# Memory attention with compact memory matrices and outputs summed in PSUM, and a gated stage whose clamp comes after the SiLU

### Which function is being tuned?

```python
# memory attention: 16 heads of 64, segments of 32 tokens, scanned one after the other
def step(carry, inp):
    mem, z = carry                                   # 64x64 and 64 for each sequence and head
    q_s, k_s, v_s, qn_s, kn_s = inp                  # q_s, k_s turned by rope, qn_s, kn_s not
    scores = where(mask, einsum('bhnd,bhmd->bhnm', q_s, k_s) * SCALE, -inf)
    sdpa = einsum('bhnm,bhmd->bhnd', softmax(scores), v_s)
    sq = elu(qn_s) + 1
    mem_out = (sq @ mem) / (sq @ z + 1e-06)
    out = beta * mem_out + (1.0 - beta) * sdpa
    sk = elu(kn_s) + 1
    prev_v = (sk @ mem) / (sk @ z)
    mem = mem + sk.T @ (v_s - prev_v)
    z = z + sk.sum(axis=2)
    return ((mem, z), out)
# then out @ w_out

# gated expert: g and l are each a product of two linear maps of the token
g = minimum(h[..., ::2], 7.0); l = clip(h[..., 1::2], -7.0, 7.0)
a = g * sigmoid(1.702 * g) * (l + 1.0)
```

### What was edited?

In the memory attention the two heads of a pair share 128 rows and 65 columns of memory: one head's state is on rows 0 to 63, the other's on rows 64 to 127, and each head is recalled by its own matmul on its 64 rows. The token-major key features are no longer projected and passed through ELU a second time: TensorE transposes the feature-major ones and ScalarE copies them. The exponentials are multiplied by (1 - beta)/sum before they are transposed, and the memory's part and the softmax's part of the output are accumulated, transposed, in the same PSUM region. Feature and value buffers are single, the loop body is one tile instead of two, and the order of the work on each engine is changed. In the gated stage the clamp of g at 7 becomes a minimum on the SiLU's result, in one operation with the product by the routing weight. Core of the diff:

```diff
 # gated_stage, VectorE (and ScalarE reads prod_g instead of g)
-                    dve.wait_ge(s.pg_ready, step + 1)
-                    wait(dve, s.sig_ready, step - 1)
-                    nc.vector.tensor_scalar(buf.g[b][:, :], buf.prod_g[:, :], 7.0, None, ALU.min).then_inc(s.g_ready, 1)
...
-                nc.vector.scalar_tensor_tensor(out=buf.gl[:, :], in0=buf.l[b][:, :], scalar=1.0, in1=buf.sig[b][:, :],
-                                               op0=ALU.add, op1=ALU.mult).then_inc(s.gl_ready, 1)
...
-                nc.vector.tensor_tensor(buf.a[b][:, :], buf.gl[:, :], cw_wide[p][:, e - 1, :], ALU.mult).then_inc(s.a_ready, 1)
+                if e == 0:
+                    nc.vector.tensor_scalar(buf.gw[:, :], buf.sig[b][:, :], GATE_TOP, None, ALU.min).then_inc(s.gw_ready, 1)
+                else:
...
+                    nc.vector.scalar_tensor_tensor(out=buf.gw[:, :], in0=buf.sig[b][:, :], scalar=GATE_TOP, in1=cw_wide[p][:, e - 1, :],
+                                                   op0=ALU.min, op1=ALU.mult).then_inc(s.gw_ready, 1)
...
+                nc.vector.scalar_tensor_tensor(out=buf.a[b][:, :], in0=buf.l[b][:, :], scalar=1.0, in1=buf.gw[:, :],
+                                               op0=ALU.add, op1=ALU.mult).then_inc(s.a_ready, 1)
 # memory_attention_stage, TensorE
-        mem = sb("mem", [P, BATCH, PAIRS, 2 * AUG])
+        mem = sb("mem", [P, BATCH, PAIRS, AUG])
...
+            def turn_phi(w, more):
...
+                for half in range(2):
+                    pe.wait_ge(s.v_copied, at(w, 2, half + 1))
+                    for k in range(4):
+                        last = nc.tensor.transpose(front_ps[2 * half][:, k * P:(k + 1) * P], phi_kT[:, 4 * half + k, :], c.ident[:, :])
+                    last.then_inc(s.phik_full, 1)
...
                 for k in range(4):
...
+                    for r in range(2):
+                        for b, seg in enumerate(segs):
+                            last = nc.tensor.matmul(back_ps[seg, 2 * half + r, k * AUG:(k + 1) * AUG], phiT[rows[r], 4 * half + k, seg],
+                                                    mem[rows[r], b, 4 * half + k, :], start=True, stop=True, skip_group_check=True)
...
+            def answers(w):
...
+                pe.wait_ge(s.mem_done, at(w, 2, 2))
+                wait_alone(pe, s.pT_ready, w + 1, s.passed)
                 for k in range(PAIRS):
-                    last = nc.tensor.transpose(back_ps[:, k // 4, (k % 4) * P:(k % 4 + 1) * P], o_sum[:, k * P:(k + 1) * P], c.ident[:, :])
+                    for b, seg in enumerate(segs):
+                        nc.tensor.matmul(back_ps[:, b, k * SEG:(k + 1) * SEG], o[seg, k * P:(k + 1) * P], c.ident[seg, seg],
+                                         start=(k == 0), stop=False, skip_group_check=True)
+                for k in range(PAIRS):
+                    for r in range(2):
+                        h = 2 * k + r
+                        for b, seg in enumerate(segs):
+                            last = nc.tensor.matmul(back_ps[rows[r], b, k * SEG:(k + 1) * SEG], v[seg, h * DH:(h + 1) * DH], eT[seg, h, :],
+                                                    start=False, stop=True, skip_group_check=True)
...
+            def tile(w):
                 more = not (isinstance(w, int) and w == TILES - 1)
...
+                recall_k(w)
+                turn_phi(w, more)
+                recall_q(w, 0)
                 if more:
...
+                    fill_q(w + 1, 0)
+                recall_q(w, 1)
                 if more:
...
+                    fill_q(w + 1, 1)
+                additions(w, 0)
                 if more:
...
+                    fill_k(w + 1, 0)
+                additions(w, 1)
+                if more:
+                    fill_k(w + 1, 1)
+                answers(w)
                 if more:
                     fill_v(w + 1)
...
+                project(w)
                 if more:
                     scores(w + 1)
 # ScalarE: copy_phi(w) copies the turned features; copy_v(w + 1) comes after back(w)
 # GpSimd: the sum of o and local is gone
-                pool.wait_ge(s.local_ready, w + 1)
-                nc.gpsimd.tensor_tensor(o_sum[:, :], o[:, :], local[p][:, :], ALU.add).then_inc(s.o_sum_ready, 1)
 # VectorE: front_local and the third front_phi are gone
+                nc.vector.tensor_tensor(e_sb[:, :, :], e_sb[:, :, :], srec[:, :].unsqueeze(2).broadcast_to([P, HEADS, SEG]),
+                                        ALU.mult).then_inc(s.soft_step, 1)
...
-                for r in range(2):
-                    part = mem[DH * r:DH * (r + 1), :, 4 * half:4 * half + 4, AUG * r:AUG * (r + 1)]
-                    last = nc.vector.tensor_tensor(part, part, back_ps[DH * r:DH * (r + 1), :, 0:4 * AUG].rearrange("p b (c e) -> p b c e", e=AUG), ALU.add)
-                last.then_inc(s.mem_done, 1)
+                part = mem[:, :, 4 * half:4 * half + 4, :]
+                nc.vector.tensor_tensor(part, part, back_ps[:, :, 0:4 * AUG].rearrange("p b (c e) -> p b c e", e=AUG), ALU.add).then_inc(s.mem_done, 1)
...
+                softmax_1(w)
+                back_u(w, 0)
+                back_u(w, 1)
+                softmax_2(w)
+                back_o(w, 0)
+                back_o(w, 1)
+                if more:
+                    front_rope(w + 1, 0)
+                back_mem(w, 0)
                 if norm:
                     norm_1(w + 2)
...
+                back_mem(w, 1)
                 if norm:
                     norm_2(w + 2)
                 if more:
...
+                    front_phi(w + 1, 0)
                     front_rope(w + 1, 1)
...
                 if norm:
                     norm_3(w + 2)
                 if more:
...
+                    front_phi(w + 1, 1)
                 back_x(w)
```

More of the change, by code:

```diff
@@ L2 @@
 from contextlib import ExitStack
+import math
 import numpy as np
@@ L304, in gated_stage @@
         buf.t3 = {h: sb(f"t3{h}", [P, BLOCK]) for h in "gl"}
-        buf.prod_g = sb("prod_g", [P, BLOCK])
+        buf.prod_g = [sb(f"prod_g{i}", [P, BLOCK]) for i in range(2)]
         buf.prod_l = [sb(f"prod_l{i}", [P, BLOCK]) for i in range(2)]
-        buf.g = [sb(f"g{i}", [P, BLOCK]) for i in range(2)]
         buf.l = [sb(f"l{i}", [P, BLOCK]) for i in range(2)]
+        buf.gw = sb("gw", [P, BLOCK])
         buf.sig = [sb(f"sig{i}", [P, BLOCK]) for i in range(2)]
-        buf.gl = sb("gl", [P, BLOCK])
         buf.a = [sb(f"a{i}", [P, BLOCK]) for i in range(2)]
@@ L801, with in_tiles @@
 BACKS = 8
[L802 to L813, removed]
+SOFT_STEPS = 5
+def in_tiles(eng, one_tile):
+    one_tile(0)
+    with eng.Fori(1, TILES - 2) as w:
+        one_tile(w)
+    one_tile(TILES - 2)
+    one_tile(TILES - 1)
 def memory_attention_stage(nc, K, io):
@@ L842, in memory_attention_stage @@
         expo = [sb(f"expo{i}", [P, INNER]) for i in range(2)]
[L843 to L847, removed]
+        phi_qT, phi_kT = sb("phi_qT", [P, PAIRS, P]), sb("phi_kT", [P, PAIRS, P])
+        phi_k, v = sb("phi_k", [P, INNER]), sb("v", [P, INNER])
         s_sb, e_sb, eT = (sb(n, [P, HEADS, SEG]) for n in ("scores", "exps", "expsT"))
@@ L863, in memory_attention_stage @@
         halves = lambda ap: ap.rearrange("p (c r) d -> p r c d", r=2)
+        segs = [slice(SEG * b, SEG * (b + 1)) for b in range(BATCH)]
+        rows = [slice(DH * r, DH * (r + 1)) for r in range(2)]
         LOADS = 9
@@ L910, in fill_k_tokens, with fill_q @@
-            def fill_k_tokens(f, halves=(0, 1)):
-                for half in halves:
-                    pe.wait_ge(s.k_copied, at(f, 2, half + 1))
[L913 to L918, removed]
+            def fill_q(f, half):
+                if half == 0:
+                    pe.wait_ge(s.xnT_ready, f + 1)
+                wait(pe, s.phik_copied, at(f, 2, half - 1))
+                fill(2 * half, w_qkv, 512 * half, s.q_full)
+                wait(pe, s.scores_read, f)
+                fill(2 * half + 1, w_rot, 512 * half, s.q_full)
@@ new lines, in fill_k, with fill_v @@
+            def fill_k(f, half):
+                pe.wait_ge(s.q_copied, at(f, 2, half + 1))
+                fill(2 * half, w_qkv, INNER + 512 * half, s.k_full)
+                pe.wait_ge(s.rot_done, at(f, 4, half + 1))
+                fill(2 * half + 1, w_rot, INNER + 512 * half, s.k_full)
+            def fill_v(f):
+                for half in range(2):
+                    column = 2 * INNER + 512 * half
+                    pe.wait_ge(s.k_copied, at(f, 2, half + 1))
+                    nc.tensor.matmul(front_ps[2 * half][:, :], xnT[:, :], w_qkv[:, column:column + 512], start=True, stop=True).then_inc(s.v_full, 1)
@@ L920, in scores @@
+            def turn_phi(w, more):
+                if more:
+                    pe.wait_ge(s.xnT_ready, w + 2)
+                for half in range(2):
+                    pe.wait_ge(s.v_copied, at(w, 2, half + 1))
+                    for k in range(4):
```

(152 more changed lines are left out.)

120 lines of the change are left out of this document (33 added, 87 removed).

### What did one profiled run look like?

How to read it: one execution, slowest core, us unless ns; L and a number is a source line. 1 busy time by engine, 2 the same in 40 slices (tenths; PEclk the granted TensorE clock), 3 DMA queues, 4 the chain that set the end, 5 groups by cost and what they waited for, 6 DMA issues and landing times. The chain is left out here.

```text
span 3671.6 us, 79255 instructions
## 1 busy us (share of the span) xinstructions
PE 2866.9 (78%) x30810; PEld 2204.1 (60%) x30810; DVE 2879.5 (78%) x5143; ACT 1844.7 (50%) x2607; POOL 1039.0 (28%) x724
## 2 busy tenths in 40 slices
PE   6999677787777777799889999655666555599998
PEld 5777565676566665677767777543222233377776
DVE  6998777877877877788877887367999877578786
ACT  3554333333333333355466666225888645366665
POOL 1221444434434444122122322153000122023232
PEclk8999899888988999899989999566555578699999
DMA  3111000000000000211120010100000000021011
GB/s 103 47 46 49 24 3 3 2 3 2 2 3 2 3 3 3 59 53 47 47 81 32 38 46 23 27 0 0 0 0 0 0 2 0 1 81 47 23 46 46
DMA packets 47751, 91.53 MB, mean 25 GB/s; under 512 B 12833, under 2 KB 36594, under 8 KB 39154
## 3 DMA queue, kind: packets, MB, share of 16 engines
q1 hardware_dynamic: 44944, 87.45, 6.9%
q10 hardware_dynamic: 2530, 0.03, 0.0%
HBM read 84.84 MB, written 2.62 MB: 24 GB/s over the span
## 5 line engine op out<-in xcount | busy, mean ns | idle before, releaser
L669 ACT ACTIVATE s_a<-s_ps_h,w_be 128x512 f32<-128x512 f32 x576 | 374.0, 684 | 153.3 <-PE s_ps_h L606 153.0
L709 POOL TENSOR_TENSOR s_acc<-s_acc,s_weighted 128x512 f32<-128x512 f32 x128 | 193.1, 1508 | 613.1 <-DVE s_weighted L756 613.1
L737 DVE TENSOR_TENSOR s_a_lo<-s_a,s_a_hi 128x1024 fp32r<-128x1024 f32 x144 | 192.6, 1337 | 152.3 <-ACT s_a_hi L673 151.2
L1801 DVE CUSTOM_DVE_ANT_0 be_logs<-be_joint,be_logs 128x1024 f32<-128x1024 f32 x256 | 293.4, 1228 | 7.6 <-ACT be_logs L1774 7.6
L1774 ACT ACTIVATE be_logs<-be_joint,b_tiny 128x1024 f32<-128x1024 f32 x256 | 281.1, 1117 | 10.0 <-PE be_joint L1744 3.4
L1744 PE MATMUL be_joint<-be_partsT_k,be_partsT_q 64*128 64x512 f32 x512 | 193.7, 761 | 95.3 <-DVE be_sums L1801 91.8
L604 PE MATMUL s_ps_h<-s_x_hi,s_w_hi 128*128 128x512 f32 x576 | 237.0, 411 | 17.4 <-ACT s_a L669 15.9
L445 POOL TENSOR_SCALAR g_l<-g_prod_l 128x512 f32<-128x512 f32 x144 | 102.8, 714 | 469.4 <-DVE g_prod_l L504 455.5
L605 PE MATMUL s_ps_h<-s_x_lo,s_w_hi 128*128 128x512 f32 x576 | 228.4, 397 | 0.0
L606 PE MATMUL s_ps_h<-s_x_hi,s_w_lo 128*128 128x512 f32 x576 | 227.9, 396 | 0.0
L578 PE MATMUL s_ps_y<-s_a_hi,s_w_hi 128*128 128x512 f32 x576 | 224.4, 390 | 0.0
(11 more groups left out here) (352 smaller groups left out, 7945.6 us busy)
## 6 DMA issues: line engine op xcount, KB each, us to landing
g_cw_wide<-g_cw_rows SPq DMA_DIRECT2D x32, 1024.0 KB, 5.6
s_cw_wide<-s_cw_rows SPq DMA_DIRECT2D x32, 1024.0 KB, 5.7
w_raw<-L_ffn_We SPq DMA_DIRECT2D x32, 256.0 KB, 5.1
ld_natural<-L_ffn_w SPq DMA_DIRECT2D x2, 1024.0 KB
X<-L_attn_x SPq DMA_DIRECT2D x4, 512.0 KB, 10.5
out<-X SPq DMA_DIRECT2D x4, 512.0 KB, 7.3
m_w_qkv<-L_attn_w_qkv SPq DMA_DIRECT2D x1, 1536.0 KB, 6.8
w_raw<-L_ffn_Ws SPq DMA_DIRECT2D x4, 256.0 KB, 3.0
```

What stands on the lines that cost most here:

```text
L669: nc.scalar.activation(a[:, k, :], ps_h[k][:, :], ACT.Silu, bias=w.be1[:, ORDER[e], k:k + 1]).then_inc(s.a_ready[k], 1)
L709: nc.gpsimd.tensor_tensor(acc[p][:, :], acc[p][:, :], weighted[e % 2][:, :], ALU.add).then_inc(s.acc_ready, 1)
L1801: nc.vector.tensor_tensor_reduce(out=flat, in0=joint_ps[k % DEPTH][:, :, :].rearrange("p a j -> p (a j)"), in1=flat, scale=1.0, scalar=0.0 ...
```

### How long did it take before?

| what | before |
| --- | --- |
| median of 3 runs | 3661.81 us |
| profiled execution | 3673.5 us, span 3671.6 us, mean granted clock 0.862 |
| busy in the span | TensorE 2866.9 us (78%), VectorE 2879.5 (78%), ScalarE 1844.7 (50%), GpSimd 1039.0 (28%) |
| gated stage, first call | first expert step at 46.6 us |
| memory attention | first X update at 433.8 us, last at 1491.5 us |
| 900 us inside it | VectorE busy 712.48 us, ScalarE 305.42, GpSimd 391.49 |

### What happened to the run time?

Run time went down by 7.9%.

The kernel after the change takes 3373.59 us (median of 4 runs, 3372.47 to 3378.75) against 3661.3 us before (median of 4 runs): a ratio of 0.9215, with a 95% interval of 0.9199 to 0.9231.

What follows compares the result with a forecast made beforehand. VectorE was taken to carry the memory attention's chain: 5.3 plus 3.7 less 4.4 us, net 4.6 us a tile, 147 us over 32 tiles. With 13 us from the gated stages, 3662 minus 160 gave about 3500 us, range 3425 to 3580.

Steps and rivals of the forecast that it cites:

- the 4.4 us a tile: Memory attention: charge for a longer tail, value fill and scores serial around the projection, and TensorE's loop restart every tile.
- a restart on TensorE: Memory attention loop: every tile pays the loop's restart instead of every second one; part of the 4.4 us charged.
- VectorE carries the chain of a tile: Memory attention: VectorE, busy 712 of 900 us, sets the tile's time; its one large wait is 5.5 us a tile.
- VectorE loses 5.3 us a tile: Memory attention: updates, key feature, local products and 1 us of GpSimd-related time go, scaling of exponentials adds about 0.7 us.
- the wait for GpSimd: Memory attention: VectorE operations far longer than their size run beside GpSimd; rope products stay, so only 1 us counted saved.
- The tail grows and next-tile work moves into it: Memory attention: 4.4 us a tile charged, against about 3.7 us of next-tile VectorE operations moved into its waiting time.
- The gated stage gives 13 us: Gated stage: one VectorE operation less a step, but TensorE busy 214.7 of 227 us; 13 us expected from both stages.
- The clash of single buffers: Memory attention: each tile waits for the one before; 2 us more a tile, about 3725 us; chance of slower 0.07.

### Why was the prediction right about the direction and wrong about the size?

The kernel became faster, by 288 us where 160 us were forecast: 8.18 us a tile of the memory attention (34.12 to 25.94) where 4.6 were forecast. The step that failed is the 4.4 us a tile that the forecast charged against the gain. In it the loop of one tile is a cost, because every tile would pay a restart on TensorE that had been paid in every second one, and the sum has no term for the instructions that a loop brings in anew.

The runs showed a gain in its place, and it is the main cause of what the forecast missed. In the memory attention the body of two tiles was loaded anew in every trip, 2.34 MB for 26 tiles, and TensorE stood idle for up to 3 us where it waited for nothing that the profile shows; the body of one tile brought in nothing between 457 and 1150 us. With two tiles put back into the loop of the new kernel, and nothing else, the time rose from 3373.6 to 3507.9 us and a tile from 25.94 to 30.27 us, while VectorE's work in it stayed at 20.1 us; the stage's mean granted clock fell from 0.98 to 0.86. A check from the other side agrees: with the loops of both kernels replaced by 32 tiles in a row, so that neither keeps anything, they differ by 4.04 us a tile; as they were, they differ by 8.18 us. So some 4.1 to 4.3 us a tile, about 130 us of the 288, come from which instructions stay loaded. The signs stood in the trace of before: the 2.34 MB, and 67 us of such idle time on TensorE in 900 us.

With the loop of two tiles kept, the change takes 3507.9 us, within 8 us of the 3500 that were forecast. That nearness is luck in part, as errors of both signs cancel in it.

Point by point:

- VectorE carries the chain of a tile, so its work counts: right. With each memory update split into two again, 2.46 us a tile more, the new kernel took 3442.1 us, 2.09 us a tile more; VectorE's wait for the update fell by some 0.6 us a tile, so a part of the added work went into a wait that was there.
- VectorE loses 5.3 us a tile: too small, it lost 6.9 us (27.0 to 20.1). The term that was mis-sized is the wait for GpSimd, counted at 1 us. With the 128x8 product by beta folded into another operation, and nothing else, the kernel before took 3600.2 us against 3668.0 us, 2.02 us a tile less. The product by (1 - beta) fell from 1159 to 176 ns besides, as GpSimd is idle where it now stands; what that is worth was not tried alone. One such wait is left: the second normalisation's 128x128 product still takes 1.97 us, and ends with a GpSimd sum, against 0.34 us for the first.
- The tail grows and next-tile work moves into it, together 0.7 us worse: the sign depends on the loop. As they stand, VectorE's time outside its work fell from 7.1 to 5.8 us. With both loops written out as 32 tiles in a row it rose, from 5.8 us (740.0 busy of 900, of 32.64) to 8.4 us (521.6 busy of 738, of 28.60), so there it is 2.6 us a tile worse. In that comparison VectorE's work falls by 6.6 us (26.8 to 20.2) and 4.0 us a tile are gained where the forecast had 4.6: the saved work and what stands against it were both under-estimated, and the errors nearly cancel. How much of the 2.6 us is the longer tail and how much TensorE's gaps is not separated: written out, the new kernel brings in 108 KB of instructions a tile and the old one 84 KB.
- The gated stage gives 13 us because TensorE fills it: right in kind, some 7 us too small. That part alone gave 20 us (3648.0 us against 3668.0), with TensorE busy for 212 of 227 us. The two calls took some 670 us before (46.6 to 376.7 and 1491.5 to 1833.6 us), not some 600.
- The clash of single buffers, the way to a slower kernel: it did not come. No wait of VectorE after is longer than 4.0 us. What single buffers cost by themselves was not tried.

What stays open: whether a loop of one tile would bring the kernel before as much, for one and two tiles were compared on the new kernel only. And the two stages behind, whose code is unchanged, took 11 us less in the profiled execution (from the first routing of the second mixture to the sum after the band attention 1352.3 us before, 1341.2 us after; 1345 to 1351 us in the six other kernels). No run isolates this; the profiled execution of before was itself 12 us longer than the median, so it may be scatter between executions.

### What carries over to other kernels?

When a loop body on TensorE consists of many short matmuls, look at the instruction queue's bytes and at the engine's waits named issue in the loop (idle time for which the profile shows no releaser): a body that comes in anew each trip costs its gaps and the time at the lower clock behind them (a mean granted clock of 0.86 in the stage here, against 0.98), and a shorter body can be worth as much as all the rest of the change: 4.3 us a tile here, against 3.9. Price a small VectorE operation by its longest instance beside GpSimd and not by its size, and look for an instance that ends when GpSimd's operation ends. A saved VectorE operation on the chain is worth its time less what turns into the next wait: 2.09 of 2.46 us here, for two memory updates.

### What did the runs show of the hardware that was not expected?

A tile of the new kernel is 108 KB of instructions for all engines together (with its loop written out as 32 tiles in a row, 2.65 and 0.14 MB came in on two instruction queues for 25.8 tiles). As the body of a loop it loads nothing once it runs: no instruction packet came in between 457 and 1150 us. A body of two such tiles loads everything in each trip, 2.77 and 0.02 MB for 24.4 tiles, 114 KB a tile. The instruction queues of the loop written out and of the two-tile loop, 457 to 1195 us:

```profile
q8 instruction: 162, 2.65, 1.4%
q14 instruction: 17, 0.14, 0.1%
```

```profile
q8 instruction: 169, 2.77, 1.6%
q14 instruction: 2, 0.02, 0.0%
```

The Trainium skill, "Runtime: NRT & Kernel Launch", section "Instruction fetch mechanics", gives TensorE 128 KiB of instruction memory and says that a jump to a target outside the current window of two pages, of 16 KiB each, stalls. The 128 KiB fit: a body of 108 KB stayed and one of two tiles did not; the limit itself was not measured. The stall agrees, with 48 and 51 us for the jump. The window's size does not: TensorE has 96% of the records in a tile, so by an estimate some 100 KB of the 108 are its own, and jumping back over them brought nothing in. The same section says that without jumps the loading is mostly hidden and that full unrolling is preferred where possible; here the measurement differs and decides, for the loop written out took 3456.8 us and the loop that stays loaded 3373.6 us, a loss of 2.66 us a tile by writing it out.

A VectorE operation with 128x8 elements is reported as 2.11 us of work when it has to wait for GpSimd and as 0.17 us when GpSimd is idle, so a busy share of VectorE holds waits. It goes the other way as well: GpSimd's second rope sum for the keys takes 3263 ns on average after the change and 2352 ns before, since VectorE's feature operation of 1.2 us now runs beside it; in the timeline of after:

```profile
804.72 1.21 DVE L1144 SCALAR_TENSOR_TENSOR m_phi_kT<-m_expo,m_relu 128x1024 f32<-128x1024 f32 x1
804.88 3.26 POOL L1089 TENSOR_TENSOR m_roped_k<-m_roped_k,m_turned_k 128x1024 f32<-128x1024 f32 x1 [0.16 <-POOL m_roped_k L1086]
```

The sum starts inside VectorE's operation, takes 0.9 us longer, and is then what TensorE's scores wait for (20.1 us of waits in the stretch after the change, 0.7 us a tile, none before):

```profile
PE m_front L916 <- POOL m_roped_k L1089: 20.1, 18, 1.1
```

So part of what the GpSimd waits gave back on VectorE seems to have returned as a wait of the scores; no run tried this alone.
